# The negated row maximum of the first eight heads in two groups, added to the scores by products with a table of ones

### What is the reference?

```python
q = q * cos + rotate_half(q) * sin
k = k * cos + rotate_half(k) * sin
attn = softmax(einsum('bhsd,bhtd->bhst', q, k) * 8 ** 0.5)     # 16 heads of 8, 512 tokens
x = layernorm(x + (attn @ v) @ Wo.T)
# FFN: sigmoid scores, two best of 8 experts by score + bias, bf16 up (176) and down,
# relu squared, plus a shared expert in float32
x = layernorm(x + experts(x) + relu(x @ sh_up.T) ** 2 @ sh_down.T)
```

### What does the change do?

The 32 pairs of heads are now in nine groups: the first chunk's first eight heads form two groups of two pairs each, the other 28 pairs seven groups of four. For the first two groups the negated maxima aren't transferred into `q_op`: the table is transposed twice, to rows 0 and 64, copied to `negrow`, and each score product of 48 rows is followed by a second product of 36 rows, with a constant table of ones that picks the head, accumulated on it. The table is loaded at the start by two transfers, and GpSimd clears the unused rows. Each group has its own `negmax` and `negrow`. The slot tables of all engines, the banks and the fills (ten before, five now, one of them in the last slot) are new; among other moves some small routing steps go from VectorE to GpSimd, and two x1 transposes are copied out by VectorE. In the new functions the branches for two heads at once and for norms on ScalarE aren't reached with these tables.

```diff
+NEG_GROUPS = (
+    (0, 2, True), (2, 2, True), (4, 4, False), (8, 4, False), (12, 4, False), (16, 4, False), (20, 4, False),
+    (24, 4, False), (28, 4, False))
+FIRST_PAIR, N_PAIRS, BY_PRODUCT = range(3)
+
+GROUP_OF = tuple(g for g, group in enumerate(NEG_GROUPS) for _ in range(group[N_PAIRS]))
+PRODUCT_ROWS = 36
...
 FILL_SLOT = (
-    15, 16, 17, 27, 32, 39, 42, 48, 54, 102)
+    21, 22, 40, 41, 236)
...
-            def negmax_rows(u):
+            def negmax_rows(g):
...
+                rows = neg_rows(g)
+                for w in range(2 if NEG_GROUPS[g][BY_PRODUCT] else 1):
+                    m = nc.tensor.transpose(misc_ps.bitcast(BF16)[HALF * w:HALF * w + rows, 7 * P:8 * P],
+                                            upper(negmax_all[g][:, :]), ident_bf[:, :])
+                m.then_inc(neg_filled, 1)
...
             def exp_scores(e):
...
-                if i == 0:
-                    pe.wait_ge(neg_placed[u % 2], 32 * (u // 2 + 1))
+                g = GROUP_OF[e // 2]
+                first, pairs, by_product = NEG_GROUPS[g]
+                j = e // 2 - first
+                if j == 0 and w == 0:
+                    if by_product:
+                        pe.wait_ge(*neg_seen(g))
+                        pe.wait_ge(neg_select_loaded, 32 * len(neg_selects))
+                    else:
+                        pe.wait_ge(neg_placed[g], 32)
                 name = EXP_BANK[e]
                 wait_bank(name)
+                if by_product:
+                    rows = slice(HALF * w, HALF * w + SCORE_ROWS)
+                    product_rows = slice(HALF * w, HALF * w + PRODUCT_ROWS)
                 for t in range(CHUNKS):
-                    m = mm(banks[name][:, P * t:P * (t + 1)], k_op[rows, pair, P * t:P * (t + 1)],
-                           q_op[rows, pair, P * c:P * (c + 1)], start=True, stop=True)
+                    dst = banks[name][:, P * t:P * (t + 1)]
+                    m = mm(dst, k_op[rows, pair, P * t:P * (t + 1)], q_op[rows, pair, P * c:P * (c + 1)],
+                           start=True, stop=not by_product)
+                    if by_product:
+                        m = mm(dst, neg_select[pairs][product_rows, w, j, :], negrow[g][product_rows, :],
+                               start=False, stop=True)
                 m.then_inc(exp_filled, 1)
                 pending[name][probs_ready] = e + 1
```

The slots of the first orders (the rest of the tables is new as well):

```diff
 REDUCE_SLOT = (
-    10, 11, 12, 13, 15, 16, 17, 18, 20, 21, 22, 23, 24, 26, 27, 28, 30, 31, 32, 33, 34, 36, 37, 38, 40, 41, 42, 43,
-    44, 50, 51, 52)
+    10, 11, 13, 14, 15, 16, 18, 19, 21, 22, 23, 24, 25, 27, 28, 29, 31, 32, 33, 34, 35, 37, 38, 41, 42, 44, 45, 46,
+    55, 56, 57, 58)
 SPLIT_SLOT = (
-    14, 19, 25, 29, 35, 39, 46, 54)
+    12, 17, 20, 26, 30, 36, 43, 50, 59)
```

More of the change, by code:

```diff
@@ L72 @@
 (P_UT, P_OT, P_RES, P_Y, P_X1T, P_GATE, P_UP0, P_UP1, P_UP2, P_DN0, P_DN1, P_BASE, P_SHARED, P_SUM0, P_SUM1) = range(15)
-(A_U, A_OT, A_X1T, A_GATE, A_SH, A_SHSQ, A_RELU0, A_RELU1, A_RELU2, A_SQ0, A_SQ1, A_SQ2, A_SCORE2) = range(13)
+(A_U, A_OT, A_X1T, A_GATE, A_SH, A_SHSQ, A_RELU0, A_RELU1, A_RELU2, A_SQ0, A_SQ1, A_SQ2, A_SCORE2, A_X1, A_OUT) = range(15)
 (D_RECIP, D_O, D_STATS, D_AGGR, D_X1, D_GDEN, D_SCORE, D_BIASED, D_TOP, D_INDEX, D_PICK, D_PICKED, D_GATE2,
- D_U, D_OT, D_SH, D_RELU0, D_RELU1, D_RELU2, D_SQ0, D_SQ1, D_SQ2, D_MUL0, D_MUL1, D_STATS2, D_AGGR2, D_OUT) = range(27)
@@ L76 @@
-(G_POW, G_ROUND, G_SHSQ, G_SQ0, G_SQ1, G_SQ2, G_SCORE2, G_POW2) = range(8)
+ D_U, D_OT, D_SH, D_RELU0, D_RELU1, D_RELU2, D_SQ0, D_SQ1, D_SQ2, D_MUL0, D_MUL1, D_STATS2, D_AGGR2, D_OUT, D_X1T) = range(28)
+(G_POW, G_ROUND, G_SHSQ, G_SQ0, G_SQ1, G_SQ2, G_SCORE2, G_POW2, G_GDEN, G_BIASED, G_PICKED, G_GATE2, G_SHIFT, G_SHIFT2) = range(14)
 NEVER = -1
 PE_SLOT = (
[4 rows of a table removed]
[4 rows of a table added]
 ACT_SLOT = (
[L84 to L87, removed]
+    (39, 48, NEVER, 76, NEVER, 93, NEVER, NEVER, 77, NEVER, NEVER, NEVER, NEVER, NEVER, NEVER),
+    (NEVER, 63, NEVER, 86, NEVER, NEVER, 92, 96, NEVER, NEVER, NEVER, 95, 91, NEVER, NEVER),
+    (NEVER, 81, 94, 98, 99, 101, 100, 103, 102, 106, NEVER, 105, NEVER, NEVER, NEVER),
+    (NEVER, 97, 104, 107, 112, 115, 108, 109, 110, NEVER, 114, 111, 113, NEVER, NEVER))
@@ L88 @@
 DVE_SLOT = (
[L89 to L96, removed]
+    (39, 40, 48, 49, 53, NEVER, 66, NEVER, 69, 75, 77, NEVER, NEVER, NEVER, NEVER, 68, 71, 74, NEVER, NEVER, 81,
+     80, 91, 95, 109, 111, 123, 54),
@@ L97 @@
+    (51, 52, 62, 65, 67, 73, 76, NEVER, 86, 89, 94, NEVER, 100, 47, NEVER, 79, NEVER, NEVER, 83, 85, 90, NEVER,
+     103, 104, 115, 119, 126, 70),
+    (63, 64, 72, 78, 82, NEVER, 96, 98, 101, 102, 105, 112, NEVER, 61, NEVER, NEVER, NEVER, NEVER, NEVER, NEVER,
+     99, NEVER, 116, 117, 121, 122, 127, NEVER),
+    (87, 88, 92, 93, 97, NEVER, 106, 107, 108, 110, 113, NEVER, NEVER, 84, NEVER, NEVER, NEVER, NEVER, NEVER, 114,
+     NEVER, NEVER, 118, 120, 124, 125, 128, NEVER))
 POOL_SLOT = (
-    (15, 16, 24, 19, 21, NEVER, 22, 32),
@@ L99 @@
-    (17, 18, NEVER, NEVER, 25, NEVER, 26, 33),
-    (20, 23, NEVER, NEVER, NEVER, 29, 30, 34),
-    (27, 28, NEVER, 31, NEVER, NEVER, NEVER, 35))
+    (13, 16, NEVER, 24, NEVER, NEVER, 19, 38, 18, 20, 25, 26, NEVER, NEVER),
+    (17, 21, 32, NEVER, NEVER, NEVER, NEVER, 39, NEVER, 23, 30, NEVER, NEVER, NEVER),
+    (22, 27, NEVER, NEVER, NEVER, NEVER, 33, 40, 28, NEVER, NEVER, 36, NEVER, NEVER),
+    (29, 31, NEVER, NEVER, NEVER, NEVER, NEVER, 41, 34, NEVER, 35, 37, NEVER, NEVER))
 MAX_SLOT = (
[3 rows of a table removed]
[3 rows of a table added]
@@ L122 @@
 PE_NEG_SLOT = (
-    31, 49, 74, 90, 109, 127, 147, 168)
+    25, 42, 49, 67, 85, 105, 123, 148, 165)
 ACT_NEG_SLOT = (
-    9, 16, 26, 34, 44, 52, 62, 71)
+    8, 15, 18, 26, 35, 44, 53, 66, NEVER)
+DVE_NEG_SLOT = (
+    NEVER, NEVER, NEVER, NEVER, NEVER, NEVER, NEVER, NEVER, 60)
+NEG_GROUPS = (
[3 more added lines that the diff above has]
+GROUP_OF = tuple(g for g, group in enumerate(NEG_GROUPS) for _ in range(group[N_PAIRS]))
@@ L133 @@
 DVE_PLACE_SLOT = (
-    NEVER, 8, NEVER, NEVER)
+    NEVER, NEVER, NEVER, 9)
 (S_ROPE_Q, S_REM_Q, S_THIRD_Q, S_THIRD_K, S_TURN_REST, S_ROPE_REST, S_REM_REST, S_THIRD_REST, S_IDENT) = range(9)
 DVE_SPLIT_SLOT = (
-    NEVER, NEVER, NEVER, 6, 7, NEVER, NEVER, NEVER, 9)
+    NEVER, NEVER, NEVER, 7, 8, NEVER, NEVER, NEVER, 6)
 POOL_SPLIT_SLOT = (
-    7, 8, 9, NEVER, NEVER, 10, 12, 13, NEVER)
+    6, 7, 8, NEVER, NEVER, 9, 11, 12, NEVER)
 WEIGHTS_SLOT = (
-    NEVER, 6, 11, 14)
+    NEVER, 10, 14, 15)
@@ L204, in build_layer @@
         v_op = sb("v_op", [P, CHUNKS, HEADS, VCOLS])
-        negmax = sb("negmax", [P, 2, 2, NEG_PARTS, UNIT_PAIRS])
-        negrow = sb("negrow", [NEG_PARTS * UNIT_HEADS, 2, P], BF16)
+        negmax_all = [sb(f"negmax{g}", [P, neg_rows(g)]) for g in range(len(NEG_GROUPS))]
+        negmax = [a[:, 0:4 * group[N_PAIRS]].rearrange("p (w n j) -> p w n j", w=2, n=NEG_PARTS)
+                  for a, group in zip(negmax_all, NEG_GROUPS)]
+        negrow = [sb(f"negrow{g}", [P, P], BF16) for g in range(len(NEG_GROUPS))]
+        neg_select = {pairs: sb(f"neg_select{pairs}", [P, 2, pairs, P], BF16) for pairs in neg_selects}
         probs = sb("probs", [P, PROB_RING, QUAD, CHUNKS * P])
@@ L228, in build_layer @@
         rstd = sb("rstd", [P, 2, CHUNKS])
+        shift = sb("shift", [P, 2, CHUNKS])
         x1 = sb("x1", [P, CHUNKS, DIM])
@@ L299, in build_layer @@
         neg_filled = sem("neg_filled")
-        neg_taken = sem("neg_taken")
-        neg_placed = [sem("neg_placed0"), sem("neg_placed1")]
+        neg_taken = [sem("neg_taken_act"), sem("neg_taken_dve")]
+        neg_placed = {g: sem(f"neg_placed{g}") for g, group in enumerate(NEG_GROUPS) if not group[BY_PRODUCT]}
+        neg_select_loaded = sem("neg_select_loaded")
+        negmax_cleared = sem("negmax_cleared")
         exp_filled = sem("exp_filled")
@@ L304, in build_layer @@
         pv_done = sem("pv_done")
-        u_taken = [sem(f"u_taken{c}") for c in range(CHUNKS)]
+        u_taken = [sem("u_taken_act"), sem("u_taken_dve")]
         ut_filled = sem("ut_filled")
@@ L310, in build_layer @@
         ot_filled = sem("ot_filled")
-        ot_taken = [sem(f"ot_taken{c}") for c in range(CHUNKS)]
+        ot_taken = [sem("ot_taken_act"), sem("ot_taken_dve")]
         y_filled = [sem("y1_filled"), sem("y2_filled")]
@@ L353, in build_layer, with neg_seen, norm_seen, taken_seen @@
                    "dn1": (0, 512), "y2": (0, 128)}
-        home = ({"ut": "mx2", "ot": "mx1", "y": "mx0", "x1t": "misc", "gate": "mx3", "sh": "mx3",
[7 rows of a table removed]
-        k_home = ("pv", "ex0", "pv", "ex0")
-        rest_home = ("pv", "pv", "ex0", "ex0")
-        proj_home = ("mx0", "mx1")
+        home = ({"ut": "misc", "ot": "misc", "y": "mx0", "x1t": "mx2", "gate": "mx3", "sh": "mx3",
[7 rows of a table added]
+        k_home = ("pv", "ex0", "ex0", "pv")
+        rest_home = ("pv", "ex0", "pv", "ex0")
+        proj_home = ("mx0", "mx1")
+        def neg_seen(g):
```

(164 more changed lines are left out.)

49 lines of the change are left out of this document (26 added, 23 removed), and 50 rows, old and new, of tables (EXP_BANK, EXP_SLOT, MAX_SLOT, PE_SLOT).

### What does the profiler show before the change?

One profiled execution on the slowest core, in us unless ns is written; L12 is line 12 of the kernel. 1 busy time (PEld: TensorE's weight loads), 2 busy tenths in 40 slices (PEclk: granted clock), 3 DMA queues, 4 the chain that ended last, 5 costly groups with the idle time before them and its releaser, 6 DMA issues.

```text
span 87.0 us, 2883 instructions; the slowest of 8 cores (84.3 to 87.0 us)
## 1 busy us (share of the span) xinstructions
PE 79.7 (92%) x1193; PEld 54.1 (62%) x1193; DVE 67.0 (77%) x138; ACT 57.9 (67%) x119; POOL 24.6 (28%) x56
## 2 busy tenths in 40 slices
PE   5999999999999899969989998999999999999910
PEld 1255554223446567637776676887789898988800
DVE  0032599999999999998999959745389877769970
ACT  0620039596799768988899689759998557897000
POOL 7994005950000000000000000033119483424670
PEclk9999999999999999999999999999999999999995
DMA  0878900282000000000000000000000000000013
GB/s 2 287 117 81 159 8 0 24 123 27 2 0 2 8 0 2 8 6 0 9 0 2 11 0 2 8 0 2 8 0 8 0 0 0 0 8 0 0 39 86
DMA packets 3280, 2.25 MB, mean 26 GB/s; under 512 B 1404, under 2 KB 2732, under 8 KB 3268
## 3 DMA queue, kind: packets, MB, share of 16 engines
q0 software_dynamic: 848, 0.75, 7.4%
q1 hardware_dynamic: 2096, 0.94, 4.2%
q10 hardware_dynamic: 324, 0.38, 1.5%
HBM read 2.53 MB, written 0.26 MB: 32 GB/s over the span
## 4 chain that ended last, share of the span: by engine, by line
PE 56%; DVE 29%; ACT 3%; issue 3%; DMA 3%; POOL 2%; POOLq 1%; SPq 1%
DVE negmax L908 22%; PE rear_ps L583 13%; PE rear_ps L593 5%; PE exp_ps L568 4%; PE max_ps L705 4%; PE max_ps L543 3%; DMA q_op<-negrow 3%; ACT probs L779 3%; PE rear_ps L568 2%; PE max_ps L605 2%; PE max_ps L649 2%; PE max_ps L646 1%; POOL rstd L1044 1%; PE exp_ps L661 1%; PE max_ps L661 1%
## 5 line engine op out<-in xcount | busy, mean ns | idle before, releaser
L908 DVE TENSOR_REDUCE negmax<-max_ps 128x2 f32<-128x1024 f32 x32 | 37.0, 1218 | 0.4 <-PE max_ps L543 0.3
L779 ACT ACTIVATE probs<-exp_ps 128x512 f32<-128x512 f32 x46 | 25.8, 599 | 1.8 <-PE exp_ps L568 1.5
L583 PE MATMUL rear_ps<-probs,v_op 128*32 128x128 f32 x512 | 16.7, 275 | 0.1
L543 PE MATMUL max_ps<-k_op,q_op 48*128 48x512 bf16 x64 | 15.7, 384 | 1.0 <-DVE negmax L908 0.9
L568 PE MATMUL exp_ps<-q_op,k_op 50*128 50x128 bf16 x184 | 14.4, 217 | 0.1
L583 PEld LDWEIGHTS rear_ps<-probs,v_op 128*32 128x32 f32 x512 | 13.2, 109 | 1.9 <-issue 1.0
L1041 POOL TENSOR_SCALAR veps<-mv 128x1 f32<-128x1 f32 x8 | 1.5, 190 | 42.2 <-DVE mv L927 42.0
L779 ACT ACTIVATE probs<-rear_ps 128x512 f32<-128x512 f32 x18 | 10.8, 602 | 3.3 <-PE rear_ps L568 2.2
L568 PEld LDWEIGHTS exp_ps<-q_op,k_op 50*128 50x128 bf16 x184 | 9.8, 94 | 3.2 <-ACT probs L779 1.2
L543 PEld LDWEIGHTS max_ps<-k_op,q_op 48*128 48x128 bf16 x64 | 4.4, 93 | 6.2 <-issue 3.5
L568 PE MATMUL rear_ps<-q_op,k_op 50*128 50x128 bf16 x72 | 7.0, 217 | 0.5 <-DMA q_op<-negrow 0.5
(11 more groups left out here) (176 smaller groups left out, 148.9 us busy)
## 6 DMA issues: line engine op xcount, KB each, us to landing
xt<-in_x_t SPq DMA_DIRECT2D x1, 256.0 KB, 3.6
wqkv_sb<-in_w_qkv ACTq DMA_DIRECT2D x1, 256.0 KB, 3.7
upm<-in_up_main POOLq DMA_DIRECT2D x1, 256.0 KB, 6.8
dnm<-in_down_main POOLq DMA_DIRECT2D x1, 256.0 KB, 4.2
q_op<-negrow SPq DMA_DIRECT2D x16, 2.0 KB
out_y<-y_out SPq DMA_DIRECT2D x4, 64.0 KB, 1.6
shup_sb<-in_sh_up SPq DMA_DIRECT2D x1, 128.0 KB, 4.2
upt<-in_up_tail POOLq DMA_DIRECT2D x1, 128.0 KB, 6.0
```

Of the source, the lines that this page charges most:

```text
L543: mm(banks[name], q_op[rows, pair, P * c:P * (c + 1)], k_op[rows, pair, :], start=True, stop=True)\
L583: m = mm(pv_ps[VCOLS * j:VCOLS * (j + 1), P * a:P * (a + 1)], v_op[:, t, UNIT_HEADS * a + QUAD * parity + j, :], probs[:, q % PROB_RING, j ...
L779: nc.scalar.activation(probs[:, q % PROB_RING, e % QUAD, :], banks[EXP_BANK[e]], ACT.Exp, scale=SCALE)\
L908: nc.vector.tensor_reduce(negmax[:, u % 2, :, 0, pp], max_ps[:, 2 * (n % 2):2 * (n % 2) + 2, :], AX.X, ALU.max, negate=True).then_inc(max_ ...
```

### What were the times without the change?

| what | value |
|---|---|
| three runs | 88.46, 89.86 and 96.18 us, median 89.86 |
| profiled execution, its own time | 88.76 us |
| its span, slowest core (3); all cores | 87.0 us; 84.3 to 87.0 |
| busy: TensorE, VectorE, ScalarE, GpSimd | 79.7, 67.0, 57.9, 24.6 us |
| granted TensorE clock, core 3 | 0.989 |
| 32 row maxima on VectorE | 37.0 us, 1218 ns each |
| 64 exponentials on ScalarE | 25.8 + 10.8 us, 599 and 602 ns each |

### What was predicted before the run?

TensorE and VectorE were taken as full from 16 to 24 us, the 32 reduces as pacing until about 44 us, then TensorE without gap until 80 us; 88.6 - 1.0 (idle time) - 0.6 (end) = 87.0 us, range 85.3 to 89.0.

### What happened to the run time?

Run time went up by 0.54%.

| kernel | median us | fastest us | ratio to the kernel before, 95% interval |
|---|---|---|---|
| before | 88.98 | 88.46 | |
| after | 89.43 | 89.20 | 1.0054 (1.0037 to 1.0071) |

The change made the kernel 0.5% slower: 0.45 us between the medians, where 1.6 us of gain were forecast. Medians here are over all executions and ratios over those in which no die of the chip was slowed down, so the two need not match exactly.

What follows compares the result with a forecast made beforehand.

Steps and rivals of the forecast that it cites:

- The first scores could be ready near 18.5 us, 5 us sooner: Hand-over of the first maxima: two reduces less (some 2.4 us) and no transfer make the first scores ready 5 us sooner.
- Idle TensorE time of 1.4 us, of which I count 1.0: TensorE, the two windows after 16 to 24 us: work pulled into 0.4 and 1.0 us idle gains 1.0 us.
- Six fills less and 32 products more cancel: TensorE ahead of the end: six fills less save 1.9 us, 32 added products cost 1.8 us, so these cancel.
- One pair of GpSimd steps off the chain at the end, 0.6 us: After the last statistics: earlier statistics of three chunks take one of three pairs off for some cases, 0.6 us gain.
- The strongest way to the other side: New banks and slots make TensorE wait for first-chunk ScalarE or GpSimd routing, taking back over 1.6 us: 89.2 us.

### Why was the prediction wrong?

The forecast was 87.0 us, 1.6 us faster; it came out at 89.43 us, 0.5% slower. Main cause: the earlier start of the exponentials brought no time, because VectorE's row maxima and TensorE's order set the pace side by side (71.8 us from a core's first row maximum to its end, before and after; the cores are compared from there because they start it at 12.4 to 15.2 us). And on one to three cores of eight TensorE's clock fell to its lower level at about 36 to 40 us, which costs such a core 1.1 us and made one of them the slowest, 87.4 instead of 87.0 us.

**"The first scores could be ready near 18.5 us, 5 us sooner": right in kind, too early.** The copy of the first maxima ended at 18.6 us, but the first score product began at 19.86 us, after ScalarE had copied a part of q, and the first exponential came 3.3 us sooner.

**"Idle TensorE time of 1.4 us, of which I count 1.0": this step failed; it gave 0.0 us.** The idle time did shrink: from 24 to 40 us from 1.4 to 0.8 us, and from 40 to 56 us, where the prediction saw no gap, from 0.9 us to none. No time came of it: TensorE ended its last products for the output at 82.98 us instead of 82.99 (cores that start alike), and was busy for 1.3 us more from 16 to 80 us. Which of its work takes this time wasn't separated. The step took free time on the busiest engine for gain, without asking what sets the pace where the work is pulled forward to. The lead of 3.3 us at the first head was 0.5 us after the eighth and gone at the ninth, as that one needs the eighth row maximum, which VectorE ended at 24.5 us in both kernels, busy for 7.97 of every 8 us. Taking away the row maxima's time (22 of them over half the keys) made the changed kernel 1.3 us quicker from the first row maximum to the end and the one before only 0.4 us. So the lead does exist and is worth 0.9 us, but only if VectorE is out of the way. With the 32 added products left out as well, it was 2.2 us.

**"Six fills less and 32 products more cancel": not so simple.** A product's price hangs on where it stands. The 32 products cost nothing in the new orders (without them a core at full clock took the same 71.8 us), 0.9 us when VectorE was relieved as well, and 0.65 us when they were put alone into the old orders. Four more fills at about 32 to 36 us cost 0.7 to 0.8 us, nearly their full time. What the six removed fills were worth wasn't measured alone. In the sum, new products took 0.65 us and new orders gave it back: 71.8, 72.5 and 71.8 us for the kernel before, the products in the old orders, and the change.

**"One pair of GpSimd steps off the chain at the end, 0.6 us": the pair left the chain, the time didn't.** The chain of waits had two pairs and the start of a third before (not three, as the prediction read it), and one and the start of a second after. But the last pair also needs the last statistics, which follow TensorE's last products: VectorE started them at 83.36 us before and 83.34 us after, and the last pair began at 83.71 and 83.65 us. The pair was in a row that ended just as the statistics came, so taking it off gave 0.06 us. This term failed too.

**The strongest way to the other side was named wrongly.** It was to be waits for ScalarE or for routing on GpSimd, 89.2 us. The time is close to that by luck: its cause was the clock, and the sum had no term for it. The change itself gave a hint: fills were in the kernel and were being taken out. Just ahead of the fall TensorE was busy for 1.72 of 2 us; then it ran at 0.5 of its clock from about 36.2 to 39.6 us. With four products of zeros put around 32 to 36 us the clock stayed on all eight cores, so it is shown that added work there prevents the fall; that the gaps bring it about is only argued. Busy time alone doesn't tell: core 0 of the changed kernel was busy for 1.71 of 2 us from 32 to 34 us, and core 1 of the kernel before for 1.72 and 1.64 of 2 us from 36 to 40 us, and both kept the clock. By the Trainium skill's page "TensorE: Matmul & The Clock Gate", section "A second HAM failure mode: psum-queue depth-cycling", short idle times of TensorE between groups of matmuls, in a kernel that cycles through PSUM banks, come often enough to make the clock go down and up again. The trace has such idle times ahead of the fall (0.28 us in 2 us), but the two cores just named have them without a fall, so the runs don't settle it. The same page, section "What's actually happening", says that the point at which the chip looks runs free and isn't set by the kernel's start. The trace agrees in this: TensorE's first products start at 0.98 us on every core of the changed kernel, but their pace doubled at about 4.5 us on core 0 and at about 10 us on core 3.

What stays open: the changed kernel wasn't run with the clock kept and nothing else altered, so the price of the fall is known from cores of one kernel that have it and cores that don't (72.9 and 71.8 us), not from a kernel with the fall removed for nothing. Why the kernel before nearly always kept its clock (3 cores of 128 had a lower mean, against 22 of 80 in the changed kernel), isn't explained by the busy times.

### What carries over to other kernels?

An early start is worth what the slowest supplier lets it keep: follow the lead to the next hand-over, here the ninth head, before a sum counts it. When two engines are near their limit in the same stretch, taking the load off one gives little (0.0 and 1.3 us here) and off both more than the sum (2.2 us), so test them together. A chain of waits names one path: before you count a step taken off it, look at what else its end waits for (a pair of GpSimd steps gone, 0.06 us). In a program timed by its slowest core, look at every core's clock, and count cores that lose it before you take out work that fills gaps. Look at the start too, by the durations of the first products: cores whose TensorE came to full pace late ended up to 2.7 us later.

### What did the runs show that was not expected?

Less work made the kernel slower: with 32 of TensorE's products left out the clock fell on seven of the profile's eight cores, and the kernel took 2.1% longer than the one before. With the row maxima cut as well it was kept on all eight (0.998 to 1.000), as it was with the products in the old orders and with the four more fills: small shifts of the load decide it, in both directions. And the pace of TensorE in the first 10 us moves a core's whole run: the first row maximum starts at 12.2 to 15.2 us from core to core over the kernels here, and where the clock doesn't fall later each core ends later by just that much. In the changed kernel the same four products of the projections took 1.88 us on core 0 and 3.56 us on core 3. The slowest core of both kernels is one with such a late start, which costs more than anything that the change moved.
